# The down projection as seven half-size products, in three phases between the stages that make its input

### What does this kernel compute?

```python
xn = _layernorm(x)
s  = attention(xn)              # 16 heads of 128, causal, window 2048; ends in ctx @ Wo
xq = activation_quant(rms_norm(xn))
g  = silu(xq @ sign(W_g).T)     # D = 2048 -> H = 8192
u  = xq @ sign(W_u).T
y  = (g * u) @ sign(W_d).T      # the down projection, 8192 -> 2048
return x + s * silu(y)
```

### Which lines change?

The down projection is computed transposed (output features on the partitions, tokens on the columns) and with the same seven-product scheme, in f16: the two halves of the output features, the two chunks of a pair, and the two halves of the tokens are the 2 by 2 blocks. It is cut in three phases, over 20, 22 and 22 chunks, each placed behind the stage that makes its chunks: behind the output projection (the plain chunks), behind pairs 0 to 10, and behind pairs 11 to 21. A phase has 8 units; a unit makes a 256 by 1,024 block of the output from 3 weight loads. The sums over phases 0 and 1 are stored in DRAM and added in the phase that follows. All chunks of a phase fit in the chip, so none is stored. The sums of the hidden chunks, of the signed weights and of the products go to VectorE, ScalarE and GpSimd; the token scale is now a multiplication by a row. The ring of weights has 7 slots. The output projection of attention is transposed too, and x is also given transposed. The sums of the tokens move from before the output projection into unit 2 of phase 0.

```diff
+NSLOT = 7
+PAIRS = [OP // 2, NP // 2, NP // 2]
+CUTS = [(0, 4, 7, 10), (0, 4, 8, 11), (0, 4, 8, 11)]
+CHUNK0 = [0, OP, OP + NP]
+QS = [range(0), range(0, NP // 2), range(NP // 2, NP)]
+HSCALE = 2.0 ** -16
+YSCALE = 2.0 ** 16
...
+for _ph in range(3):
+    LOADS += [(m, q, r) for q in QS[_ph] for m in "gu" for r in range(2)]
+    LOADS += [("d", _ph, u, j) for u in range(8) for j in range(3)]
+NLOAD = len(LOADS)
+AT = {load: n for n, load in enumerate(LOADS)}
 NWO = 2 * OP
-NS = NWO + 16
-ND = 2 * FC + 16
-NLOAD = ND + FC
...
-def ws_col(s):       return WB + s * 2048 if s < 4 else xn_col(8 + s - 4)
...
+def ws_col(n):       return WB + (n % NSLOT) * 2048 if n % NSLOT < 4 else xn_col(8 + n % NSLOT - 4)
...
+def td_col(d, i):    return ATT + (d % 4) * 1536 + i * 512
...
+def unit(ph, u):     return 8 * ph + u
...
+BANKS = [("o", n) for n in range(32)]
+for _ph in range(3):
+    BANKS += [("p", q, name) for q in QS[_ph] for name in PRODUCTS]
+    BANKS += [("d", unit(_ph, u), name) for u in range(8) for name in DOWN]
+BANK_OF = {use: n % 8 for n, use in enumerate(BANKS)}
+BEFORE = {use: BANKS[n - 8] for n, use in enumerate(BANKS) if n >= 8}
...
+            def down(ph, u):
+                U, cuts = unit(ph, u), CUTS[ph]
+                for j in range(3):
+                    d, ld = down_load(ph, u, j), AT["d", ph, u, j]
+                    p0, p1 = cuts[j], cuts[j + 1]
+                    n = (p1 - p0) * 128
+                    w0 = ws_col(ld)
+                    e.wait_ge(s_sign, signs_through(ld))
+                    if u == 0:
+                        e.wait_ge(s_sh, CHUNK0[ph] // 2 + p1)
+                    at = {"1": w0, "2": w0 + n, "7": w0 + 2 * n, "3": w0 + 3 * n,
+                          "5": td_col(d, 0), "6": td_col(d, 1), "4": td_col(d, 2)}
+                    for name in DOWN:
+                        use = ("d", U, name)
+                        if j == 0:
+                            bank_free_for(use)
+                        if name == "5":
+                            e.wait_ge(s_td, d + 1)
+                        for p in range(p0, p1):
+                            a, b = 2 * p, 2 * p + 1
+                            x = {"1": hid(a, 0), "2": hid(b, 0), "7": hid(a, 1), "4": hid(b, 1),
+                                 "5": f16(sh_col(p, 0), 512), "6": f16(sh_col(p, 1), 512),
+                                 "3": f16(sh_col(p, 2), 512)}[name]
+                            mm = e.matmul(BANK[BANK_OF[use]], f16(at[name] + (p - p0) * 128, 128), x,
+                                          start=(p == 0), stop=(p == cuts[3] - 1))
+                        if j == 2:
+                            mm.then_inc(s_dp, 1)
+                    if j < 2:
+                        mm.then_inc(s_dl, 1)
...
-            for mb in range(4):
-                for c in range(16 if mb < 3 else LASTC):
-                    e.wait_ge(s_sign, signs_through(ND + mb * 16 + c))
-                    if mb == 0 and c == 5:
-                        e.wait_ge(s_h, 4 * NP)
-                    if mb == 0 and c >= 7:
-                        e.wait_ge(s_hl[c - 7], 16)
-                    for qt in range(8):
-                        down(mb, c, qt)
...
+            for ph in range(3):
+                if ph > 0:
+                    pairs(ph)
+                for u in range(8):
+                    down(ph, u)
...
 
             def sums_of_tokens():
                 e.wait_ge(s_u, 2 * OP)
-                for r in range(2):
-                    e.wait_ge(s_cxst[r], 16 * 16)
-                    e.wait_ge(s_evst[r], 16 * 28)
+                e.wait_ge(s_o, 32)
+                for r in range(8):
+                    e.wait_ge(s_sst[r], 64)
                 e.tensor_tensor(S1, A21, A22, ALU.add).then_inc(s_sa, 1)
...
+            def sums_of_hidden(p):
+                nonlocal hsum
+                h1, h2, h4 = (f16(sh_col(p, i), 512) for i in range(3))
+                a11, a12, a21, a22 = hid(2 * p, 0), hid(2 * p + 1, 0), hid(2 * p, 1), hid(2 * p + 1, 1)
+                e.tensor_tensor(h1, a21, a22, ALU.add).then_inc(s_shc, 1)
+                hsum += 1
+                e.wait_ge(s_shc, hsum)
+                e.tensor_tensor(h2, h1, a11, ALU.subtract).then_inc(s_shc, 1)
+                hsum += 1
+                e.tensor_tensor(a21, a11, a21, ALU.subtract).then_inc(s_shc, 1)
+                e.wait_ge(s_shc, hsum)
+                hsum += 1
+                e.tensor_tensor(h4, a12, h2, ALU.subtract).then_inc(s_sh, 1)
...
+            def sums_of_down(ph, k):
+                u, j = divmod(k, 3)
+                d, ld = down_load(ph, u, j), AT["d", ph, u, j]
+                n = (CUTS[ph][j + 1] - CUTS[ph][j]) * 128
+                w0 = ws_col(ld)
+                e.wait_ge(s_sign, signs_through(ld))
+                if k >= 4:
+                    pu, pj = divmod(k - 4, 3)
+                    if pj < 2:
+                        e.wait_ge(s_dl, 2 * unit(ph, pu) + pj + 1)
+                    else:
+                        e.wait_ge(s_dp, 7 * unit(ph, pu) + 7)
+                elif ph > 0:
+                    e.wait_ge(s_p, product("g4" if k < 2 else "u4", QS[ph][-1]))
+                four_sums(*(f16(w0 + i * n, n) for i in range(4)),
+                          *(f16(td_col(d, i), n) for i in range(3))).then_inc(s_td, 1)
...
-            sums_of_tokens()
...
+            def down_bank(U, name, dst, other):
+                e.wait_ge(s_dp, down_product(U, name))
+                e.tensor_tensor(dst, BANK[BANK_OF["d", U, name]], other, ALU.add).then_inc(s_dc, 1)
+            def down_sums(U):
+                x = XD[U % 2]
+                e.wait_ge(s_dcp, 2 * U + 1)
+                down_bank(U, "6", x[CW], x[C1])
+                e.wait_ge(s_dc, down_sum(U, "6"))
+                down_bank(U, "2", x[C1], x[C1])
+                down_bank(U, "7", x[CW7], x[CW])
+                e.wait_ge(s_dw5, U + 1)
+                down_bank(U, "3", x[CW5], x[CW5])
+                e.wait_ge(s_dc, down_sum(U, "7"))
+                down_bank(U, "4", x[CW], x[CW7])
+            def scale_rows(u, t):
+                U = unit(2, u)
+                x = XD[U % 2][TILES[t]]
+                half = tile_place(t)[1]
+                e.wait_ge(s_pa, 4 * (U - 8) + t + 1)
+                e.tensor_tensor(x, x, f32(CBC + half * 1024, 512), ALU.mult).then_inc(s_fs, 1)
...
+            for ph in range(3):
+                for q in QS[ph]:
+                    pair(q, ph)
+                if ph > 0:
+                    sums_of_down(ph, 1)
+                    last_of_up(QS[ph][-1])
+                for u in range(8):
+                    sums_of_down(ph, 3 * u + 2)
+                    if u < 7:
+                        sums_of_down(ph, 3 * u + 3)
+                    if ph == 2 and u > 0:
+                        for t in range(4):
+                            scale_rows(u - 1, t)
+                    if u < 7:
+                        sums_of_down(ph, 3 * u + 4)
+                    elif ph < 2:
+                        sums_of_weights(0, QS[ph + 1][0], ph + 1)
+                    if ph == 0 and u == 2:
+                        sums_of_tokens()
+                    if ph == 2 and u > 0:
+                        for t in range(4):
+                            add_x(u - 1, t)
+                    down_sums(unit(ph, u))
+            for t in range(4):
+                scale_rows(7, t)
+            for t in range(4):
+                add_x(7, t)
 
...
+            def down_copies(ph, u):
+                U = unit(ph, u)
+                x = XD[U % 2]
+                if u < 2:
+                    if ph > 0:
+                        e.wait_ge(s_h, 4 * QS[ph][-1] + 4)
+                elif ph < 2:
+                    e.wait_ge(s_pst[U % 2], 64 * (U // 2))
+                else:
+                    e.wait_ge(s_out[U % 2], 64 * (u // 2))
+                for dst, name in ((C1, "1"), (C5, "5")):
+                    e.wait_ge(s_dp, down_product(U, name))
+                    e.copy(x[dst], BANK[BANK_OF["d", U, name]]).then_inc(s_dcp, 1)
+            def gate_rows(u):
+                for t in range(4):
+                    x = XD[unit(2, u) % 2][TILES[t]]
+                    e.wait_ge(s_fs, 4 * u + t + 1)
+                    e.activation(x, x, AF.Silu, scale=YSCALE).then_inc(s_fy, 1)
...
+            def load_rows(dst, src, u, signal):
+                for o in range(2):
+                    e.dma_start(out=dst[:, o], in_=src[u + 8 * o]).then_inc(signal, 16)
+            def load_parts(ph, u):
+                U = unit(ph, u)
+                if U > 8:
+                    e.wait_ge(s_pa, 4 * (U - 8))
+                load_rows(PART, d_part[ph - 1], u, s_ppl)
...
+            def load_last(u):
+                if u >= 2:
+                    e.wait_ge(s_fg, 4 * (u - 1))
+                    e.wait_ge(s_fx, 4 * (u - 1))
+                for col, src, signal in ((s3_col(u), d_s, s_s3[u % 2]), (x3_col(u), x_fm, s_x3[u % 2])):
```

(188 more changed lines are left out.)

375 lines of the change are left out of this document (161 added, 214 removed).

### What did one profiled run look like?

How to read it: one execution, slowest core, us unless ns; L and a number is a source line. 1 busy time by engine, 2 the same in 40 slices (tenths; PEclk the granted TensorE clock), 3 DMA queues, 4 the chain that set the end, 5 groups by cost and what they waited for, 6 DMA issues and landing times.

```text
span 2555.0 us, 37069 instructions; the slowest of 8 cores (2538.6 to 2555.0 us)
## 1 busy us (share of the span) xinstructions
PE 2469.3 (97%) x13057; PEld 1222.7 (48%) x13216; DVE 1259.3 (49%) x2081; ACT 1089.2 (43%) x1016; POOL 387.2 (15%) x484
## 2 busy tenths in 40 slices
PE   5987899999999999999999999999999999999999
PEld 3543355555555555555555444444444444444444
DVE  3454256666665666665666224676676660101011
ACT  4654233333333333457777203445445552323241
POOL 0000000000000000000000002445455450000000
PEclk9999899999999999999999999999999999999999
DMA  9745666636656556855564677555556559867581
GB/s 223 204 139 144 173 102 113 124 87 133 122 120 73 125 113 137 194 124 99 90 128 83 142 150 144 91 92 107 110 109 111 108 106 224 180 141 150 98 176 47
DMA packets 270932, 328.09 MB, mean 128 GB/s; under 512 B 163232, under 2 KB 204704, under 8 KB 267552
## 3 DMA queue, kind: packets, MB, share of 16 engines
q0 software_dynamic: 42752, 163.60, 35.9%
q1 hardware_dynamic: 224544, 136.95, 23.6%
q10 hardware_dynamic: 3456, 25.17, 3.1%
HBM read 358.68 MB, written 63.44 MB: 165 GB/s over the span
## 4 chain that ended last, share of the span: by engine, by line
PE 83%; DMA 6%; DVE 4%; issue 3%; ACT 3%; DVEq 0%; SPq 0%; POOL 0%; ACTq 0%; POOLq 0%
PE sc L540 13%; PE pa L389 12%; PE sc L605 11%; PE pa L385 9%; PE pa L540 5%; PE pa L605 4%; PE pav L456 4%; PE sc L412 4%; PE sc L516 3%; PE pa L477 3%; PE pav L540 3%; PE pav L419 2%; PE pa L494 2%; PE pav L605 2%; DVE sc L730 2%
## 5 line engine op out<-in xcount | busy, mean ns | idle before, releaser
L1026 ACT ACTIVATE AR<-AR 128x2048 f16<-128x2048 bf16 (+1 forms) x192 | 360.0, 1906 | 292.4 <-DMA AR<-wd 201.6
L389 PE MATMUL pa<-AR 128*128 128x512 bf16 x1536 | 359.8, 381 | 0.1
L540 PE MATMUL sc<-AR 128*128 128x512 f16 x1552 | 341.3, 379 | 0.0
L730 DVE CUSTOM_DVE_ANT_0 sc<-sc,MASK 128x1920 f32<-128x1920 f32 x128 | 277.0, 2164 | 116.4 <-PE sc L412 112.9
L1019 ACT COPY AR<-pav 128x1024 bf16<-128x1024 bf16 x95 | 96.1, 1012 | 493.9 <-PE pav L419 493.9
L605 PE MATMUL sc<-AR 128*128 128x512 bf16 x1254 | 284.7, 379 | 1.4
L1010 ACT ACTIVATE AR<-sc,smx 128x2176 bf16<-128x2176 f32 x128 | 265.9, 2078 | 14.9 <-DMA AR<-AR 8.7
L385 PE MATMUL pa<-AR 128*128 128x512 bf16 x1122 | 263.5, 379 | 1.6 <-issue 0.2
L540 PEld LDWEIGHTS sc<-AR 128*128 128x128 f16 x1552 | 151.8, 98 | 183.2
L911 DVE TENSOR_TENSOR AR<-AR,SIL 128x512 f32<-128x512 f32 x32 | 22.0, 688 | 396.7 <-ACT SIL L1098 396.7
L389 PEld LDWEIGHTS pa<-AR 128*128 128x128 bf16 x1536 | 143.1, 98 | 151.6 <-issue 4.0
(11 more groups left out here) (118 smaller groups left out, 2835.3 us busy)
## 6 DMA issues: line engine op xcount, KB each, us to landing
AR<-wg POOLq DMA_DIRECT2D x64, 512.0 KB, 5.1
AR<-wu POOLq DMA_DIRECT2D x64, 512.0 KB, 5.9
AR<-wd POOLq DMA_DIRECT2D x64, 512.0 KB, 7.2
AR<-x_tm ACTq DMA_DIRECT2D x16, 1024.0 KB, 7.6
d_v<-AR SPq DMA_DIRECT2D x24, 512.0 KB, 6.1
d_k<-AR SPq DMA_DIRECT2D x24, 512.0 KB, 6.9
AR<-d_k POOLq DMA_DIRECT2D x16, 768.0 KB, 9.0
AR<-d_v POOLq DMA_DIRECT2D x16, 768.0 KB, 6.2
```

Source lines behind the costliest of these rows:

```text
L389: mm = e.matmul(bank, AR[:, w0:w0 + 128], tokens(0, b if kind == "k" else 4 + b, k), start=(k == 0), stop=(k == DC - 1))
L540: mm = e.matmul(BANK[m % 8], f16(w0 + k * 128, 128), a[:, k], start=(k == 0), stop=(k == 7))
L730: chain(e.tensor_tensor_reduce(SC[:, 128:2048], SC[:, 128:2048], MASK[:, 128 * t + 128:128 * t + 2048], -SCALE, 3e38, ALU.add, ALU.min, sm ...
L1026: e.sign(out, AR[:, w0:w0 + 2048]).then_inc(s_sign, 1)
```

### How fast was the old version?

| | |
|---|---|
| time, median of 3 runs | 2555.18 us (2551.23 to 2761.82) |
| span of the profiled execution, slowest core | 2555.0 us |
| spans of all cores | 2538.6 to 2555.0 us |
| TensorE busy | 2469.3 us (97%) |
| VectorE, ScalarE, GpSimd busy | 49%, 43%, 15% |
| TensorE share of the chain that ended last | 83% |
| DMA | 328.09 MB, mean 128 GB/s |

### Did it help?

New time over old: 1.0045, so close to no change.

| | before | after |
|---|---|---|
| time, median of 20 runs | 2555.2 us (2550.34 to 3017.09) | 2569.82 us (2555.36 to 2952.55) |
| ratio to before, 95% interval | | 1.0045 (1.0029 to 1.0061) |
| span of the profiled execution, slowest core | 2555.0 us | 2557.7 us |
| spans of all cores | 2538.6 to 2555.0 us | 2534.0 to 2557.7 us |
| TensorE busy | 2469.3 us (97%) | 2436.4 us (95%) |

The kernel is 0.45% slower (by 0.29 to 0.61%): 256 matmuls are gone and nothing is won. The highest times of both columns are of executions in which the cores of a die were granted a lower clock; the ratios leave them out.

The account below looks back on a forecast made before the run. TensorE was taken to bound the last stage, with nothing else waited for. 2555 - 55 (fewer matmuls) + 7 (other engines) + 20 (DMA) + 7 (end) = 2534 us, range 2508 to 2578 with 8 chances in 10.

Parts of the forecast that it names:

- 55 us saved: Down projection: seven products need 1,792 matmuls, 256 fewer; at 0.2155 us each that takes away 55 us, all on the path.
- 7 us for the other engines: Phase 2 units of 16.6 us: ten GpSimd operations, about 15 us of VectorE fit barely; 7 us including phase boundaries.
- a dear operation: VectorE's work per phase 2 unit: first ones of twelve half-precision sums counted as dear, 1.8 us at 1,024 columns.
- 20 us for the DMA in the last phase: Phase 2: 45 MB in 133 us, some 187 us of DMA; loads ahead and longer rows make about 155, 20 waiting.
- 7 us for the end: Behind the last matmul: a longer chain of steps on four tiles than the 5 us before, 7 us more.
- The way to the other side: Phase 2 DMA at only 211 GB/s: 45 MB take 213 us, time about 2620 us; slower by over 2% 0.11.

### Why the prediction missed

The forecast was 2534 us, 0.8% faster: 55 us for the 256 matmuls, less 7 for the other engines, 20 for the DMA in the last phase and 7 for the end. Measured were 2569.82 us and a ratio of 1.0045. The main cause is that in the last phase VectorE was held up inside its own operations by GpSimd's: the phase took 163.1 us where its matmuls need 132.9. With GpSimd's operations there cut to 8 columns it took 143 to 151 us; with the same small operations and as many full ones on a buffer that nobody waits for it took 163.1 again.

**55 us saved: right.** The down projection's matmuls took 442.0 us before and need 386.7 us now, 55.3 less. The first phase takes 121 us for 560 of them, and with both limits of the last phase taken away (GpSimd's operations small and the row loads cut to 16 columns) that one takes 132.9 us for 616. The whole kernel is then 2510.77 us, 0.9804 of before (0.9749 to 0.9859).

**7 us for the other engines, since "that fits barely": the step that failed.** The prediction added up VectorE's operations at the durations of single rows, 15 us of 16.6 a unit, as if the engines ran side by side for free. A half-precision sum of 384 columns took 0.36 us in the first phase and 3.69 us in the last; some 60 us of VectorE's 164 in that phase were such waiting, it was busy 150 of 160 us, and TensorE lost 30 us: 23.5 in waits for banks (its accumulators) that VectorE or ScalarE had to empty, and about 5 of the remaining 7 at half the clock, 1.2 GHz, behind three of these waits (granted clock 0.84 and 0.88, 0.72, and 0.73 in the 6 us windows there). The trace before had the sign of it: in the stage ahead the first of the four weight sums took 1.82 us on average and the second, of the same size, 0.69, with GpSimd busy half of the time. The prediction took this for a dear operation. It was a wait. Of its 29 executions from 1700 to 2050 us of the kernel before, 15 took 0.68 to 0.69 us with no operation of GpSimd beside them, and 14 took 2.6 to 3.3 us beside two or three. One of each (start, length, what; L790 is that sum):

```profile
1709.89 1.28 POOL L1397 TENSOR_TENSOR SIL<-SIL,AR 128x512 f32<-128x512 f32 x1
1709.95 3.00 DVE L790 TENSOR_TENSOR AR<-AR 128x1024 f16<-128x1024 f16 x1
1711.12 1.27 POOL L1397 TENSOR_TENSOR AR<-AR 128x512 f32<-128x512 f32 x1
...
1723.24 0.69 DVE L790 TENSOR_TENSOR AR<-AR 128x1024 f16<-128x1024 f16 x1
```

The change raised GpSimd's work from 387 to 578 us, and so what VectorE can be held up by.

The Trainium skill, "SBUF — State Buffer", section "Who interferes with whom", states that a VectorE instruction with two inputs in SBUF contends with a GpSimd instruction that reads SBUF, for an interface that they share, and that one with at most one such input, outside some faster modes, does not. The traces agree: the weight sums and row operations, both inputs in SBUF, went from 0.36 to 3.69 and from 0.68 to 1.35 us on average in the groups hit most; the bank sums, with one input in PSUM, stayed at 0.68 us in every kernel.

**20 us for the DMA in the last phase: the size was near, the place wrong.** With GpSimd small, that phase took 10 to 18 us more than its matmuls, and the chain of waits ran through the loads of partial sums. But in the changed kernel this limit lies under the other one: with the loads of partial sums, attention output and x cut to 16 columns the phase still took 161 to 164 us. The two limits of this stage did not add; the larger counted. The DMA's price fell elsewhere, behind the second phase. There is one buffer for the partial sums, so each load starts only when the last additions are done. In the timeline of the changed kernel on the slowest core, GpSimd stood idle for 10 us until the last of them had come (L1678 is its addition of partial sums, L1612 its first operation for the next pair):

```profile
2097.72 0.92 SPq L1407 DMA_DIRECT2D MASK<-d_part  x2
...
2110.97 4.92 POOL L1678 TENSOR_TENSOR AR<-AR,MASK 128x512 f32<-128x512 f32 x4 [9.99 <-DMA MASK<-d_part]
...
2115.86 1.25 POOL L1612 TENSOR_TENSOR SIL<-AR 128x512 f32<-128x512 f32 x1
```

and the first pair of the next stage waited for VectorE's sums, the first of which (L925) had waited 10.7 us for that operation of GpSimd. TensorE paid again with the clock, which fell to half (1.2 GHz) in the second of the windows below (window, its length, then busy us of TensorE, its weight loads, VectorE, ScalarE and GpSimd, granted clock, DMA share, GB/s):

```profile
2118.12 2.30 PE L617 MATMUL pa<-AR 128*128 128x512 f16 x8 [2.27 <-DVE SIL L925]
2121.15 3.57 PE L617 MATMUL sc<-AR 128*128 128x512 f16 x8 [0.74 <-DVE AR L925]
2127.22 9.96 PE L617 MATMUL sc<-AR 128*128 128x512 f16 x32 [2.50 <-DVE AR L885]
```

```profile
2116.00:2124.00 8.00, 5.14 (x15) 1.73 (x16) 4.38 (x3) 1.89 (x3) 7.96 (x8) 0.72 0.83 228
2124.00:2132.00 8.00, 5.50 (x14) 1.79 (x13) 7.38 (x10) 5.75 (x6) 3.93 (x5) 0.50 0.62 110
```

The stretch from the first pair to the last cost 0.5 to 12.7 us, another number on each core, and nothing (664.5 us on all cores) with the loads cut. Cutting them took the ratio from 1.0045 to 0.9983, 16 us. The profiled execution took 2559.23 us, 10.6 less than the median of the timed ones; that this same wait was longer on the slowest core of the others is likely, but no trace here shows it.

**7 us for the end: too small, it was 19.** From the start of the last matmul to the end the kernel took 5.3 us before and 24.7 us after. The timeline of the changed kernel there, behind the last matmul (L1049 and L1057 are VectorE's token scale and addition of x, L1649 GpSimd's multiplication by the attention output):

```profile
2538.15 5.83 POOL L1678 TENSOR_TENSOR AR<-AR,MASK 128x512 f32<-128x512 f32 x4
2539.51 6.69 DVE L1049 TENSOR_TENSOR AR<-AR 128x512 f32<-128x512 f32 x4 [1.32 <-POOL AR L1678]
...
2543.93 6.73 POOL L1649 TENSOR_TENSOR AR<-AR 128x512 f32<-128x512 f32 x4
2546.12 5.69 DVE L1057 TENSOR_TENSOR AR<-AR 128x512 f32<-128x512 f32 x4
...
2547.94 4.27 SPq L1454 DMA_DIRECT2D out<-AR  x4
```

Four row operations of VectorE that take 0.68 us alone take 6.7 us in all, each beside an operation of GpSimd: here too the two engines hold each other up (GpSimd's four take 1.5 and 1.7 us each, 1.27 alone). VectorE's eight took 12.4 us where 5.4 would do, so about 7 of the 19 us are the same contention; the rest is the longer chain of steps on four tiles. With GpSimd's operations cut to 8 columns and the row loads to 16, 12.5 us were left of the 24.7.

The way to the other side was drawn as the DMA at 211 GB/s in the last phase, with 2620 us. That phase had 249 GB/s from 2380 to 2500 us, and what made the kernel slower was not this. VectorE held up by GpSimd was on neither side.

### What carries over to other kernels?

Before work is given to an idle GpSimd, look at what VectorE does at the same time: in these runs operations of VectorE with both inputs in SBUF were held up beside GpSimd's, so for such work the two engines' times come near to adding up, and those with an input in PSUM were not. A group whose mean is far above that of its twin of the same size may be a wait and not a price: look at its single executions, with and without the other engine at work. When a stage has several resources near full, forecast each limit by itself; here the largest counted, and the other's price fell at the stage's edge, where a single buffer ties a load to the last use.

### What did the runs show of the hardware that was not expected?

- A held operation of VectorE can be kept out through several of GpSimd's: a sum of 0.35 us took 5.33 us, through four additions of GpSimd in a row (4.93 us). On the slowest core of the changed kernel this came six times from 1977 us on, and each time the sum had begun, by the trace, 0.16 to 0.20 us before the first addition. Where the same sum began 0.4 us after an operation of GpSimd (five times), it took 1.2 to 1.3 us, to 0.2 or 0.3 us past the end of that one. In the row operations at the end the two took turns, at 1.67 us a piece.
- A small operation is held too: row operations of 8 columns, 0.16 us alone, took 2.0 us on average in one group.
- A wait of TensorE of 2.3 us that ended at 2118 us was followed by a granted clock of 0.72 over 2116 to 2124 us and 0.50 (1.2 GHz) over the next 8, with two more waits, of 0.7 and 2.5 us; it was 0.93 over the 8 us behind these and then full again. Single waits of 3.2 us in the last phase were followed by a lower clock in some cases (0.84, 0.72) and in others not (1.00).
